# Eighteen products without use on TensorE at the end of layer two of a graph network

## The edit

TensorE runs three products ahead of the gather wait of group 113's first tile and three ahead of that of its tile 4, five and three ahead of those of group 114, and four after its last product of layer two, ahead of its wait for the last additions. Each multiplies the identity matrix with 512 columns of `sh` and writes a PSUM tile that nobody reads. All else stays.

```diff
+IDLE = {(GROUPS - 3, 0): 3, (GROUPS - 3, 4): 3, (GROUPS - 2, 0): 5, (GROUPS - 2, 4): 3, (GROUPS, 0): 4}
...
                     for j in range(n):
                         if not own_weights and j in (a for a, b in CHUNKS):
+                            idle_products(IDLE.get((s, j), 0))
                             wait_gathered(pe, f, it, o, 1 if j else 0)
...
+                def idle_products(n):
+
+                    for i in range(n):
+                        nc.tensor.matmul(hid_ps[:], ident_sb[:], sh[:].rearrange("p t k -> p (t k)")[:, 0:HID], start=True, stop=True)
...
                 with passes(pe) as r:
                     stages(pe, r, stage, GROUPS + 2)
+                    if not own_weights:
+                        idle_products(IDLE[GROUPS, 0])
                     pass_over(pe, r)
```

## What the kernel has to compute

```python
h = jnp.maximum(_layernorm(x, axis=-1), 0.0)
ss, vv = (s[src], v[src])                      # 64 scalars and 32 vectors of h, gathered by edge
out0 = C0 * (ss * e0 @ W1 + dot * INV3 @ W2)   # dot: vv with e1
out1 = C1 * (p3 + p4 + p5)                     # products with W3, W4, W5
m = jnp.concatenate([out0, out1.reshape(-1, 3 * MUL1)], axis=1)
m_agg = jax.ops.segment_sum(m, dst, num_segments=n)
h = jnp.concatenate([hs, hv.reshape(n, 3 * MUL1)], axis=1)   # m_agg with Ws, Wv
return x + jax.nn.relu(h)
```

## The kernel as it stood

| what | us |
|---|---|
| median of 3 runs | 2900.96 |
| lowest, highest | 2897.1, 2902.78 |
| profiled execution, its time | 2903.46 |
| its span | 2901.6 |
| TensorE busy | 2081.2 (72%) |
| VectorE busy | 1706.9 (59%) |
| mean granted TensorE clock | 0.823 |

### Its profile

How to read it: one execution, slowest core, us unless ns; L and a number is a source line. 1 busy time by engine, 2 the same in 40 slices (tenths; PEclk the granted TensorE clock), 3 DMA queues, 4 the chain that set the end, 5 groups by cost and what they waited for, 6 DMA issues and landing times.

```text
span 2901.6 us, 56579 instructions
## 1 busy us (share of the span) xinstructions
PE 2081.2 (72%) x15973; PEld 1693.1 (58%) x15973; DVE 1706.9 (59%) x3030; ACT 171.2 (6%) x359; POOL 1334.1 (46%) x1424
## 2 busy tenths in 40 slices
PE   6676776767677667666766757777787677877866
PEld 4354554545455445544544546777777677877866
DVE  4564555455555556454655585666565675766664
ACT  4000000000000000000000030000000000000000
POOL 4434344443434344443434345554555555555552
PEclk8787787777777778777878778898998889998988
DMA  5221222221222122222222122222222222222222
GB/s 193 63 58 50 59 66 55 62 66 51 62 57 68 52 65 64 54 59 59 55 61 70 50 76 53 58 61 55 59 54 57 57 53 59 62 59 59 58 56 60
DMA packets 109725, 181.13 MB, mean 62 GB/s; under 512 B 30072, under 2 KB 74480, under 8 KB 109248
## 3 DMA queue, kind: packets, MB, share of 16 engines
q0 software_dynamic: 66672, 113.88, 16.1%
q1 hardware_dynamic: 35592, 60.39, 6.5%
q10 hardware_dynamic: 7112, 2.94, 0.4%
HBM read 170.37 MB, written 6.72 MB: 61 GB/s over the span
## 4 chain that ended last, share of the span: by engine, by line
PE 38%; issue 31%; SPq 14%; another core or an unknown queue 5%; DVE 5%; ACTq 5%; DVEq 1%; DMA 0%; ACT 0%; POOL 0%; POOLq 0%
PE sums L1281 14%; SPq L794 12%; PE sums L1302 7%; PE w_ps L1245 5%; ACTq L794 4%; PE hid_ps L1231 3%; PE w_ps L1309 3%; PE sums L1319 2%; SPq L791 2%; PE sums L1285 1%; DVE arena L1108 1%; ACTq L791 1%; DVE arena L1102 1%; DVE match L1066 0%
## 5 line engine op out<-in xcount | busy, mean ns | idle before, releaser
L909 POOL DMA_INDIRECT g<-node_table,src x1382 | 1309.4, 947 | 1488.3 <-DVE arena L1102 724.4
L1281 PE MATMUL sums<-arena,sel 128*32 128x160 f32 x6448 | 451.9, 323 | 468.0 <-issue 448.3
L1281 PEld LDWEIGHTS sums<-arena,sel 128*32 128x32 f32 x6448 | 259.6, 115 | 697.3 <-issue 686.0
L1309 PE MATMUL w_ps<-split,match 128*128 128x320 f32 x3325 | 573.9, 329 | 120.5 <-issue 65.5
L1309 PEld LDWEIGHTS w_ps<-split,match 128*128 128x128 f32 x3325 | 534.3, 203 | 141.4 <-issue 79.3
L1127 DVE STREAM_TRANSPOSE turned<-sums 128x160 f32<-128x160 f32 x232 | 80.0, 345 | 547.9 <-PE sums L1281 416.3
L1066 DVE TENSOR_TENSOR match<-hid_ps,node_id_sb 128x3200 fp32r<-128x3200 f32 x105 | 361.6, 3458 | 2.1 <-ACT hid_ps L950 1.1
L1285 PE MATMUL sums<-g,sel 128*128 128x160 f32 x1612 | 265.6, 318 | 128.2 <-DMA g<-node_table 47.8
L1285 PEld LDWEIGHTS sums<-g,sel 128*128 128x128 f32 x1612 | 245.6, 203 | 135.2 <-issue 80.9
L1108 DVE TENSOR_TENSOR arena<-w_ps,g 128x384 f32<-128x384 f32 (+3 forms) x693 | 298.7, 459 | 21.6 <-PE w_ps L1245 18.0
L1302 PEld LDWEIGHTS sums<-split,match 128*128 128x128 f32 x1350 | 280.4, 261 | 35.6 <-issue 35.6
(11 more groups left out here) (112 smaller groups left out, 907.9 us busy)
## 6 DMA issues: line engine op xcount, KB each, us to landing
g<-node_table SPq DMA_DIRECT2D x2304, 0.6 KB
g<-node_table ACTq DMA_DIRECT2D x2304, 0.6 KB
arena<-edge_feat_dram SPq DMA_DIRECT2D x60, 512.0 KB
g<-node_table,src POOLq DMA_INDIRECT x1382
named<-src_rows_dram SPq DMA_DIRECT2D x30, 320.0 KB
named<-src_rows_dram SPq DMA_DIRECT2D x30, 128.0 KB
X<-x_dram SPq DMA_DIRECT2D x5, 400.0 KB, 6.8
sh<-edge_sh_dram SPq DMA_DIRECT2D x1, 1624.0 KB
```

The lines of the kernel that those rows point to most:

```text
L909: nc.gpsimd.indirect_dma_start(out=g[:, slot(p, u, j), :], out_offset=None, in_=table[layer], in_offset=bass.IndirectOffsetOnAxis(ap=src[: ...
L1281: last = nc.tensor.matmul(sums[at, o % 2, 0:width].rearrange("p (m n) -> p m n", n=WIN), sel[:, o % 2, j, at], row, tile_position=(0, k * ...
L1309: last = nc.tensor.matmul(banks[:, BANK_OF[i], 0:2 * D], match[MATCH_OF[i]][:, t, :], split[:, t, :], start=(t == 0), stop=(t == NT - 1))
```

## Measured

| what | before | with the change |
|---|---|---|
| median, us | 2902.69 (16 runs) | 2918.12 (16 runs) |
| lowest to highest, us | 2893.93 to 2913.45 | 2899.02 to 2926.57 |
| span of the profiled execution, us | 2901.6 | 2907.7 |
| the same from the start of group 112's sums to the end | 26.40 | 36.76 |
| before the start of group 112's sums | 2875.20 | 2870.94 |

What follows compares the result with a forecast made beforehand. The end of layer two was taken as bound by one chain from group 113 on (TensorE, VectorE, transposes, stores); 10.5 us at L1319 plus about 0.4 us at the transposes, about +10.9 us, gave 2911.8 us, likely 2907 to 2916.

Steps and rivals of the forecast that it cites:

- That no gather is waited for behind the new products: Groups 113 and 114: no wait behind the products is for a gather; group 114's last is issued 20 us before its sums.
- The price of a product, 0.86 us: Each new 512-column product on TensorE: two full-precision passes of 0.43 us, 0.86 us in all.
- The sum of 10.9 us: End of layer two: 14 products move L1319 by 10.5 us, the last four cost about 0.4 us more.
- "Nothing returns" by the clock: End of layer two: granted clock already 1.00 in these stretches, so the products give back no time.
- The rival: Timed runs' end: clock sinks in gaps, about 10 us of half-speed passes restored, ending near 2901 us; no separate chance given.
- the sum of the tail, +10.9 us on a start of 2900.96 us: Whole kernel: everything behind the products follows, total about +10.9 us, predicted 2911.8 us.

## Review

### Why the prediction was right in its mechanism and wrong in its size

The main cause of the measured outcome: 14 products of 512 columns stand on the path that ends last, in front of sums that wait for no transfer, and take 12.0 us of it, of which a wait of 1.45 us for VectorE and smaller overlaps take back about 1.8 us. This accounts for 10.4 us of the timed 14.2; the rest is open, see below. The time from the start of group 112's sums to the end grows from 26.40 to 36.76 us, +10.36 us; with the change timed and traced a second time, it was 36.73 us. With the products narrowed from 512 columns to 32, as many instructions in the same places, the kernel took 1.5 us more than before (-4.1 to +6.7) instead of 14.2 (9.3 to 19.2). With 14 more of the wide ones in the same places it took 23.5 us more (16.0 to 31.1), and its end grew by another 12.00 us.

**That no gather is waited for behind the new products: right.** The last gather of group 114 was issued at 2861.95 us, over 20 us ahead of its sums (2883.70), and in the traces after no sum behind a product waits for a transfer.

**The price of a product, 0.86 us, worked out as two passes of 0.43 us: right.** Three products took 2.57 us from start to start, 0.857 each, and ten took 8.58 us. The Trainium skill, "FP8 and Floating Point Precision", section "TensorE Precision Notes", says that true FP32 takes four passes through the array, and "TensorE: Matmul & The Clock Gate", under "Wait — 56ns, not 53.3ns?", gives 215.7 ns from start to start for 512 columns at the full clock; worked out from the two pages, as an estimate, that is 0.863 us, and the trace agrees. The prediction's two passes are the two MATMUL entries that the profile counts for each product, 0.43 us from start to start.

**The sum of 10.9 us: right within 0.6 us, for the tail.** The first 14 products move the last products with the node weights by 10.19 us (predicted 10.5), the last four move the transposes by 0.41 us (predicted 0.4, though its own 3.4 less 2.87 us is 0.5), and the end comes 0.24 us sooner behind them (not predicted). The last four without the others lengthened the tail by 0.31 us, and leaving them out of the change shortened it from 36.76 to 36.52 us: they are nearly hidden in a gap of 2.87 us.

**"Nothing returns" by the clock: right, to within some tenths of a microsecond.** The granted clock was 1.00 in the stretch before the first product and through the products. The rival, that in other executions the clock sinks in the end's gaps, names a thing that does happen: two traces, one with the four products ahead of the transposes narrowed to 32 columns and one without them, showed a clock of 0.53 and 0.67 while those ran, and 6.65 and 5.28 us for them instead of 4.0 to 4.1. Its price was wrong by far: the end came 10.05 and 9.67 us after their start, against 9.73 us at full clock. With the four wide products it came 9.46 to 9.68 us after (five traces). So in these traces they gave back at most some 0.6 us, not 10. Behind the transposes the DMA engines are busy with the stores for a share of 0.73 to 0.88 at either clock; that the stores hide the slow transposes is argued from this, not tested.

**The step that failed: that the sum of the tail, +10.9 us on a start of 2900.96 us, is the whole change of the median, with nothing for the rest of the kernel.** The prediction put at nothing what the first 2,870 us of the kernel add from run to run, and its range, 2907 to 2916 us, left 4 to 5 us on either side for it, with three times of before (2897.1 to 2902.78) to go by. The median of 2918.12 us is 6.3 us above the forecast and 2.1 us above the range. Of these 6.3 us the start gives 1.7: the median of 16 runs of before is 2902.69 us. The difference gives 4.5: the medians are 15.4 us apart where the sum said 10.9. None of it is in the tail, which came out 0.5 us shorter than predicted. Sixteen runs of the kernel before spread from 2893.93 to 2913.45 us, and sixteen with the change from 2899.02 to 2926.57. The part ahead of the tail spreads as widely: in four traces taken on one chip, of kernels whose TensorE instructions are the same up to there, group 112's sums began at 2863.94, 2874.09, 2876.49 and 2882.48 us, while the tail repeats: +10.36 and +10.33 us in the two traces of the change. Whether scatter alone put the difference above the sum, or a second cost too, is not settled. Chips differ by more: the kernel before takes 2906.22 us on one (28 runs) and 2875.32 us on another (20 runs).

**Fillers ahead of a true wait for data.** Moved to group 111, ahead of a wait of 11.73 us for a transfer, the 14 products lengthened the time from that group's start to the next one's by 5.15 us, against the 10.2 us that they cost where the change puts them. They were not free: the block took 19.4 us instead of 12.0, the first six passes 8.30 us with idle time that no wait in the profile explains, the others 11.12 us at a granted clock of 0.85. The 25 products behind them that find source rows, now at a granted clock of 1.00 instead of 0.61, gave 2.05 us back.

**What stays open.** The tail explains 10.4 us of the timed difference, with the change timed and traced twice; whether the 4 to 6 us above it are a cost or scatter is not settled. The table gives all kernels, in us against the kernel before on the same chip; the traced figure is that of the tail, and for the products moved to group 111 it has the 5.15 us of that group in it.

| kernel | medians apart | timed difference (interval) | traced |
|---|---|---|---|
| the change | +15.4 | +14.2 (9.3 to 19.2) | +10.4 |
| the change, on a second set of times | +14.0 | +16.7 (9.8 to 23.3) | +10.3 |
| 14 more products | +16.3 | +23.5 (16.0 to 31.1) | +22.4 |
| without the last four | +12.7 | +12.8 (4.1 to 21.8) | +10.1 |
| 14 moved to group 111 | +9.3 | +9.8 (3.7 to 15.8) | +5.5 |
| all narrowed to 32 columns | -0.9 | +1.5 (-4.1 to +6.7) | +2.1 |
| the last four alone | -0.4 | -1.2 (-6.7 to +4.6) | +0.3 |

Every interval holds the traced figure. By the timed difference the five rows with 14 or more wide products lie 1.1 to 6.4 us above it. But the second and the fifth row share one set of times of before, the third, fourth, sixth and seventh another, and by plain medians the kernel with the most products lies 6 us below it. For the change itself, an estimate from the single times (standard deviation 5.7 us before, 7.0 us with it, 16 each) gives the difference an error of 2.3 us, so that 3.8 us above the tail are less than two errors. With the products at the end no trace shows a cost ahead of group 112: the products run after it, the narrowed ones put as many instructions in the same places, and in the change's first trace that part was 4.3 us shorter than before. A small second cost of the wide products is not excluded.

### What to carry to other kernels

A filler product is free only if something behind it still has to be waited for, and only up to the length of that wait: here 3.4 us of products in a gap of 2.87 us cost 0.4 us, and 12.0 us of them with 1.45 us to take back cost 10.2. Even ahead of a wait of 11.73 us the 14 products cost 5.2 us, because their block ran longer than they do elsewhere. Read the idle time just ahead of the place and what ended it, and whether the wait in question comes before or after the filler in the engine's program. A granted clock of 1.00 on both sides of a gap in one trace does not say that it is so in the next (here 0.53 and 0.67 in two others), so read too what a low clock there costs the end: 0.3 us here. A single trace can carry a difference of 10 us exactly where the instructions differ, while three timed runs of this kernel of 2900 us didn't tell how far a median would move; size the range by many runs, or make it wider.

### What the runs showed of the hardware that was not expected

- **TensorE can stand idle where the profile shows nothing to wait for.** With 14 products moved ahead of a wait for rows, six instructions in a row on TensorE (weight loads and passes in turn) began 0.70 us apart, where 0.43 us is a pass at full clock: weight loads at 2845.00, 2846.39 and 2847.80 us, passes at 2845.70, 2847.09 and 2848.50. No semaphore stands between them in the program; the DMA share in those 8.3 us was 0.38, and row loads of ScalarE's queue stand in the trace from 2842.83 to 2853.81. The same pattern stands in the kernel before, between 2781 and 2788 us for one, as single passes with "issue" in front of them, also under row loads. What delays them was not tried. The Trainium skill, "Runtime: NRT & Kernel Launch", section "Instruction fetch mechanics", says that an engine's instructions are fetched in blocks by a DMA queue of their own and that the cost is mostly hidden; whether these gaps are such a fetch no run here shows.
- **The clock at the end is not the same from trace to trace.** After a gap of 2.1 to 2.9 us on TensorE the transposes ran at 1.00, 0.67 or 0.53 of the full clock; with four wide products in the gap they took 4.02 us in all five traces that had them.
